# Attention heads: softmax sums split, combined and started at other steps; the order of statistics at the turn to the output projection

### Which function is being tuned?

```python
x = x + layernorm(attn(layernorm(x)))       # causal softmax attention, 16 heads, output projection Wo, bo
x = x + layernorm(ffn(layernorm(x)))        # ffn: per-token int8 quantization, int8 weight, scales, bias

# attn, per head:
q = x @ Wq + bq;  k = x @ Wk + bk;  v = x @ Wv + bv
probs = softmax(q @ k.T * 128 ** -0.5 + causal)
y = probs @ v
# ffn:
scale = max(abs(x).max(-1), 1e-7) / 127
q = clip(round(x / scale), -128, 127)
out = (q @ weight.T) * scale * w_scale + bias        # then float16
```

### Which lines change?

In the even plan the steps at which a chunk's sums are split and combined become given lists. The splits stay at 10, 15, 21, 34, 51, 72; the combinations go from 14, 19, 24, 37, 54, 75 to 14, 19, 25, 38, 55, 78 (75 and 78 are steps 6 and 9 of the next head; after the last head the combination stays at 6). The sums of the second chunk, of six key tiles, are taken two steps later. As the combinations move, the row-norm bounds of the first two jobs go from steps 11 and 29 to 30 and 32. The odd plan's lists are what they were. At the turn, the third tile's projection waits for ScalarE's copy instead of VectorE's product, and VectorE takes the third tile's statistics before the second tile's quantization scale.

```diff
-        self.late = [2 if len(ks) < 6 else 0 for ks in self.keys]
-        self.split_at, self.comb_at = [], []
-        last = LAG + 6
+        self.late = [2 if len(ks) <= 6 else 0 for ks in self.keys]
+        self.split_at, self.comb_at = splits, combs
         for c in range(self.NC):
-            end = self.first[c + 1] - 1
-            self.split_at.append(max(end + LAG + 1 + self.late[c], last + 1))
-            self.comb_at.append(max(self.split_at[-1] + 3, last + 5))
-            last = self.comb_at[-1]
+            assert splits[c] > self.first[c + 1] - 1 + LAG + self.late[c]
+            assert combs[c] > splits[c] > (combs[c - 1] if c else combs[-1] - self.N)
...
     def comb_due(self, g):
+        if g >= H * self.N:
+            return (H - 1, self.NC - 1) if g == H * self.N + LAG + 3 else None
...
-         [[5, 4, 3], [0, 1, 2]], True, 30),
+         [[5, 4, 3], [0, 1, 2]], True, 30,
+         [10, 15, 21, 34, 51, 72], [14, 19, 25, 38, 55, 78]),
...
-         [[7, 6, 5, 4], [3, 0, 1, 2]], False, 46),
+         [[7, 6, 5, 4], [3, 0, 1, 2]], False, 46,
+         [27, 55, 87], [30, 58, 90]),
...
                         if j == 2 and n == 2:
-                            w.wait_ge("y_ev", H * NC)
+                            w.wait_ge("yc_ok" if pl.copies else "y_ev", H * NC)
...
-            def norm_end(parts, i, tag):
+            def norm_moments(parts, i, tag):
                 if i >= 1:
                     w.wait_ge("sd_" + tag, i)
                 v.bn_aggr(mv[:, :], parts[:, :, :]).then_inc(S["ag_" + tag], 1)
+
+            def norm_scalars(i, tag):
                 w.wait_ge("sd_" + tag, i + 1)
...
-            def norm_of(src, i, tag, waits=None):
+            def norm_end(parts, i, tag):
+                norm_moments(parts, i, tag)
+                norm_scalars(i, tag)
+
+            def norm_stats(src, i, tag, waits=None):
...
-                norm_end(bn6, i, tag)
+                norm_moments(bn6, i, tag)
+
+            def norm_of(src, i, tag, waits=None):
+                norm_stats(src, i, tag, waits)
+                norm_scalars(i, tag)
...
             second_norm(1, 3)
-            quant_scale(1)
             i = 4
             for j in range(2, NQ):
                 w.wait_ge("nm_c", i)
-                norm_of(ps[:, 0:4, :].rearrange("p a b -> p (a b)"), i, "c", ("o_mm", 4 * j + 1))
+                norm_stats(ps[:, 0:4, :].rearrange("p a b -> p (a b)"), i, "c",
+                           ("o_mm", 4 * j + 1))
                 if j == 2:
+                    quant_scale(1)
                     quant_out(1)
+                norm_scalars(i, "c")
                 first_residual(j)
```

More of the change, by code:

```diff
@@ L32, with __init__ @@
 class Plan:
-    def __init__(self, tiles, chunks, queries, jobs, rounds, copies, o_from):
+    def __init__(self, tiles, chunks, queries, jobs, rounds, copies, o_from, splits, combs):
         self.tiles, self.chunks, self.queries, self.jobs = tiles, chunks, queries, jobs
```

### What did one profiled run look like?

The page is one execution under the profiler, slowest core; times in us unless marked ns, Lnnn a source line. Parts: engine busy times, 40 slices in busy tenths (PEclk is TensorE's granted clock), DMA queues, the critical chain, the costliest instruction groups (busy, mean ns, idle before and its releaser), DMA issues.

```text
span 2204.6 us, 35276 instructions; the slowest of 8 cores (2147.8 to 2204.6 us)
## 1 busy us (share of the span) xinstructions
PE 2077.2 (94%) x11037; PEld 973.5 (44%) x11252; DVE 1380.4 (63%) x2403; ACT 1003.0 (45%) x1437; POOL 244.9 (11%) x444
## 2 busy tenths in 40 slices
PE   4799999999999999999999999998899999999997
PEld 2354444444444444444444444444344444444443
DVE  3552322466776676676667766776577777777776
ACT  4650000466556555655565565556633333333332
POOL 0000100010011011101100110013001111111111
PEclk8999999999999999999999999999999999999998
DMA  8743312110221122012202210255443333333332
GB/s 210 219 149 78 70 40 63 38 40 11 43 41 27 26 41 43 14 37 43 42 10 43 43 40 11 43 99 135 152 146 113 108 115 115 115 115 105 100 104 77
DMA packets 167392, 168.67 MB, mean 77 GB/s; under 512 B 135842, under 2 KB 146594, under 8 KB 158498
## 3 DMA queue, kind: packets, MB, share of 16 engines
q1 hardware_dynamic: 157412, 124.38, 18.5%
q0 software_dynamic: 9792, 41.95, 9.4%
HBM read 140.61 MB, written 44.04 MB: 84 GB/s over the span
## 4 chain that ended last, share of the span: by engine, by line
PE 81%; DVE 9%; issue 5%; DMA 3%; ACT 2%; DVEq 0%; POOL 0%; SPq 0%; ACTq 0%; POOLq 0%
PE ps L721 22%; PE ps L708 12%; PE ps L896 12%; PE ps L880 11%; PE ps L756 9%; PE ps L773 7%; PE ps L787 3%; DVE rb L1149 2%; DVE rb L1147 1%; DMA wv<-wv_p 1%; PE ps L815 1%; DMA xin<-x_seq 1%; DVE hi L1135 1%; PE ps L797 1%; DVE lo L1137 1%
## 5 line engine op out<-in xcount | busy, mean ns | idle before, releaser
L946 ACT ACTIVATE P<-ps,negb 128x512 bf16<-128x512 f32 (+2 forms) x1104 | 677.8, 617 | 478.5 <-PE ps L756 465.6
L721 PE MATMUL ps<-xT,wqk 128*128 128x384 bf16 (+1 forms) x2997 | 736.8, 353 | 3.5
L721 PEld LDWEIGHTS ps<-xT,wqk 128*128 128x128 bf16 x3072 | 297.0, 98 | 259.4 <-issue 3.0
L756 PE MATMUL ps<-kq 128*128 128x512 bf16 (+2 forms) x1086 | 376.2, 346 | 11.9 <-ACT P L946 10.2
L773 PE MATMUL ps<-P,v_sb 128*128 128x512 bf16 (+3 forms) x1072 | 366.6, 344 | 20.6 <-DVE P L1127 19.0
L708 PE MATMUL ps<-wv,xT 128*128 128x512 bf16 x1312 | 296.8, 384 | 9.8 <-DMA wv<-wv_p 7.8
L896 PE MATMUL ps<-xT,qx 128*128 128x512 bf16 x1317 | 291.8, 379 | 1.4
L880 PE MATMUL ps<-xT,yj 128*128 128x512 bf16 x1191 | 274.6, 380 | 1.3
L708 PEld LDWEIGHTS ps<-wv,xT 128*128 128x128 bf16 x1344 | 131.7, 99 | 166.1 <-issue 17.5
L896 PEld LDWEIGHTS ps<-xT,qx 128*128 128x128 bf16 x1344 | 131.5, 98 | 158.6
L1080 DVE TENSOR_SCALAR kq<-ps,bqk 128x384 bf16<-128x384 f32 (+1 forms) x192 | 131.0, 683 | 87.0 <-PE ps L721 86.3
(11 more groups left out here) (91 smaller groups left out, 1713.6 us busy)
## 6 DMA issues: line engine op xcount, KB each, us to landing
xin<-x_seq SPq DMA_DIRECT2D x21, 1024.0 KB, 6.1
x<-x_seq SPq DMA_DIRECT2D x21, 1024.0 KB, 5.0
out<-x SPq DMA_DIRECT2D x20, 1024.0 KB, 3.8
v_g<-vst SPq DMA_DIRECT2D x84, 128.0 KB, 1.7
v_sb<-v_g SPq DMA_DIRECT2D x16, 672.0 KB, 4.8
yj<-yt_h SPq DMA_DIRECT2D x21, 512.0 KB, 5.8
wv<-wv_p POOLq DMA_DIRECT2D x16, 512.0 KB, 10.5
wqk<-wq_p POOLq DMA_DIRECT2D x16, 512.0 KB, 5.2
```

The lines of the kernel that those rows point to most:

```text
L721: mm = pe.matmul(ps[:, JOB + job % 2, 0:n * 128], wqk[p][:, 0 if kind == "q" else 1, kc, :], xt_cols(pl, a, n, kc), start=(kc == 0), stop= ...
L756: pe.matmul(ps[:, S_BANK + s % 2, q0 * 128:n * 128], k_cols(pl, h, kt, 1), q_cols(pl, h, a + q0, n - q0), start=True, stop=True).then_inc( ...
L946: a.activation(P[:, s % RP, q0 * 128:m], ps[:, S_BANK + s % 2, q0 * 128:m], AF.Exp, bias=negb[:, k:k + 1], scale=SCALE).then_inc(S["exp_ok ...
```

### How long did it take before?

| what | us |
|---|---|
| median of 3 runs | 2204.31 (2201.59 to 2579.76) |
| profiled execution | 2206.36 |
| its span, slowest core (core 0) | 2204.6 |
| spans of cores 0, 2, 4, 6 | 2204.6, 2198.6, 2198.2, 2197.1 |
| spans of cores 1, 3, 5, 7 | 2152.3, 2148.3, 2149.1, 2147.8 |
| TensorE busy, core 0 | 2077.2 (94%) |
| VectorE busy | 1380.4 (63%) |
| ScalarE busy | 1003.0 (45%) |
| TensorE in the chain that ended last | 81% |

### Faster or slower?

The kernel needs nearly the same time, 0.21% less.

The changed kernel takes 2198.8 us (median of 22 runs, 2196.37 at the least) against 2204.36 us of the kernel before: by medians of all runs 5.6 us less. The ratio is 0.9979 with a 95% interval of 0.9971 to 0.9986, that is 4.6 us less, 3.1 to 6.4 us. The forecast was 14 us.

A forecast was written before the change was run, and what follows sets the result against it. The prediction took TensorE, running almost without a gap, as the limit in the heads. Its terms summed as 26 - 12 - 1 + 1 = 14 us less, giving 2190 us, range 2174 to 2206.

The forecast's parts named there:

- Removed waits: TensorE's waits in the heads for sums, masked tiles and a combination go: 1.7 us a head, 26 us over 15 heads.
- the sums of the second chunk: In the heads, taking these sums later removes their wait for the split of the chunk before, 0.89 us a head.
- half of the wait for masked tiles: In the heads, moving the last chunk's combination three steps takes its inversion away from three masked tiles: 0.44 us a head.
- The third chunk's wait: In the heads, the third chunk's combination one step later covers its wait of 0.38 us.
- What comes back: At step 12 ScalarE's second-chunk copy needs the last chunk's later product; TensorE loses 0.8 us a head, 12 us in all.
- The rival in the forecast: In the heads the copy holds up ScalarE, then TensorE, by 2.5 us a head: 2215 us; no separate chance given.
- The last head: In the last head, whose steps are shorter, 1 us more may be lost.
- The turn: At the turn the 2.06 us wait goes, but the next product waits for ScalarE anyway; 1 us gain kept.
- Another rival, that removed waits are taken back by the clock: From a follow-up's forecast: TensorE with fewer gaps gets a lower granted clock, time back towards 2204 us; no chance given.

### Why was the prediction right in its mechanism and wrong in its size?

The forecast was 14 us less, as 26 us of waits removed, 12 us given back, 1 us lost in the last head and 1 us gained at the turn. The kernel became 5.6 us faster by medians, 4.6 us by the ratio with an interval of 3.1 to 6.4 us.

**The main cause.** The gain of the change was mostly given back by one of its own numbers: the last chunk's combination at step 78, step 9 of the next head, instead of 75. It sends the inversion of that chunk, 1.76 + 1.73 us of reciprocals and a 0.69 us product, into VectorE's list ahead of the first chunk's inversion and the masked tiles of steps 15 to 17, with two splits in between. VectorE then has 11.40 us of work without a break in a stretch for which TensorE alone would need some 9.7 us (an estimate: the 11.42 us that it took, less its waits of 1.34 and 0.33 us), and TensorE waits for it: on scores behind ScalarE's copy, which needs the last chunk's product, 21.4 us in 13 heads where it was 3.7 us, 1.36 us a head. With only this combination put back to 75 (one row-norm bound goes back with it) the kernel took 2190.6 us, 8.2 us less than the changed kernel, and a head 73.94 instead of 74.69 us; with only the later sums and nothing else of the change it took 2192.4 us.

**Removed waits: right.** The forecast gave the sums of the second chunk 0.89 us a head. The changed kernel has no such wait, and that part alone brought 11.5 us (8.4 to 14.3), against 13 us. It gave half of the wait for masked tiles, 0.44 us, a guess that came near: 11.4 us fell to 4.3 us in 13 heads, 0.55 us each. The third chunk's wait, 0.38 us, went as well, but 0.15 us a head stands now ahead of the sums for a key bound (1.9 us, ended by nothing that the profile shows). Over 15 heads the three come to 27 us, 25 us with this new wait taken off, where 26 us were forecast.

**What comes back: the term that was mis-sized.** The step read: ScalarE's copy of the second chunk's values, at step 12, needs the product of the last chunk of the head before, which with the later combination ends some 2 us after the copy could start, and TensorE loses 0.8 us a head, 12 us in all. The place was right. But ScalarE stood still for 3.10 us, and TensorE lost 1.36 us a head, 20 us in 15 heads. VectorE's work was about right, 4.4 + 1.25 = 5.65 us in the forecast and 5.40 us in the trace (859.15 to 864.55 us). The time that it was set against was not: the forecast took three steps at 1.07 us, the mean of a whole head, 3.2 us, but ScalarE was ready for the copy 2.40 us after the inversion began (at 861.55 us). By the starts of their scores, steps 9 to 12 took 2.76 us in the changed kernel, 0.92 us each; in the kernel before they took 4.46 us, 1.29 us of it two of the waits that the change removes. The 8 us between 12 and 20 are the larger part of the miss. The rival in the forecast, the same wait at 2.5 us a head and 2215 us in all, was too large: 1.36 us were measured.

**What the forecast did not see: the copy is only the first place to feel it.** With a buffer of its own for the copy, the changed kernel still took 2198.4 and 2200.8 us, and 74.68 us a head: the waits on exponentials fell to 3.6 us and those for masked tiles rose from 4.3 to 18.9 us. With that buffer and 2 us a head less of the first chunk's reciprocals (most of that inversion left out) it took 2172.9 us, with the shorter reciprocals alone 2192.8 us. Two results of one queue were late side by side, and freeing one of them moved the wait to the other. The buffer in the kernel before changed nothing (2202.7 against 2202.9 us), so it had no price of its own.

**The last head: twice as dear.** 1 us was set aside for it, 2.3 us went in the profiled execution. The wait for the first y tiles, which come back by DMA for the output projection, rose from 1.71 to 5.06 us. Most of this is a gain that could not be kept: TensorE began to wait 3.0 us sooner, 34.1 instead of 37.1 us after the last head's key maximum (a wait of 4.56 us for a masked tile, which the kernel before has in this head, is gone), and the tiles came 0.3 us later, after 39.2 instead of 38.9 us. In the 4 us behind the wait the granted clock was 0.50, the 1.2 GHz level, where the kernel before had 1.00, the 2.4 GHz level. Windows of TensorE: stretch, its length, busy time (instructions), granted clock, DMA share, GB/s; first the changed kernel,

```profile
1554.00:1558.00 4.00, 3.24 (x8) 0.50 0.50 157
```

then the kernel before behind its shorter wait:

```profile
1563.00:1567.00 4.00, 3.54 (x22) 1.00 0.41 122
```

The first nine matmuls behind the wait took 3.69 us (1554.76 to 1558.45), in the kernel before 1.89 us (1563.45 to 1565.34). From the first projection of a y tile in the last head to the third tile's, the changed kernel took 52.4 us (1554.8 to 1607.2) and the kernel before 50.4 us (1563.5 to 1613.9), so the slow stretch costs about 2 us. Matmuls of 512 columns started at 1555.14, 1555.57 and 1555.99 us in the slow stretch, and at 1560.24, 1560.46 and 1560.67 us later. The Trainium skill, TensorE: Matmul & The Clock Gate, Part 1, has them start 426.7 ns apart at the lower level and 215.7 ns at the upper; the trace agrees. This loss is not the later combination's alone: with that put back to 75 TensorE waited 2.96 us for the y tiles, with only the later sums 2.32 us, and in the 4 us around the first projection the granted clock was 0.68 and 0.57.

**The turn: right in kind.** The wait of 2.06 us for VectorE's last product went, and the next product waited 3.99 instead of 2.47 us, since ScalarE's normalization of the third tile came only a little earlier. What is left is 0.5 us; 1 us was kept.

**Another rival, that removed waits are taken back by the clock.** In the heads there is nothing of it: the granted clock is 1.00 over 500 to 1500 us in both kernels, and where the buffer and the short reciprocals together took 25.7 us of waits out of 13 heads (31.6 to 5.9 us), 29.7 us in 15 heads, the kernel was 31.5 us faster than the one before.

### What carries over to other kernels?

A wait is named after the result that came last, but what has to be counted is the list of the engine that makes it: add up all its work from the point that is moved to the next result that another engine needs, and compare it with the time that the other engine takes for these steps. Where that list has no gap, another buffer for one consumer only passes the wait to the next consumer; work has to leave the stretch, or start earlier. And a change of several numbers is worth taking apart: here one condition brought 11.5 us, and another number gave 8 us away.

### What did the runs show of the hardware?

A reciprocal of VectorE took 0.35 us on 128x32, 1.35 us on 128x192 and 1.76 us on 128x256 values, fp32 from PSUM: (1.35 - 0.35) / 160 = 6.25 ns a column, while the products and casts beside it took 0.48 to 0.56 us for 384 columns, under 1.5 ns a column. The Trainium skill, VectorE: DVE Perf Modes, Walkthrough: the 8-slice pipeline in each mode, says that the reciprocal is an iterated divide in hardware, with a repeat count; no run here shows how it is made. The 6.25 ns is the price to plan with. Two reciprocals a chunk are thus the largest piece of VectorE's list at a head's start: 6.19 of the 11.40 us (1.76 + 1.73 + 1.35 + 1.35).
